# A conditioned sequence model on eight cores: the local rotation frame in the scan, key stacks by transposing DMA, and a split MLP product

**Trace summary.** One profiled execution on the slowest core, in us unless ns is written; L12 is line 12 of the kernel. 1 busy time (PEld: TensorE's weight loads), 2 busy tenths in 40 slices (PEclk: granted clock), 3 DMA queues, 4 the chain that ended last, 5 costly groups with the idle time before them and its releaser, 6 DMA issues.

```text
span 255.8 us, 4003 instructions; the slowest of 8 cores (248.9 to 255.8 us)
## 1 busy us (share of the span) xinstructions
PE 221.8 (87%) x1492; PEld 154.1 (60%) x1492; DVE 180.1 (70%) x413; ACT 117.2 (46%) x192; POOL 91.5 (36%) x121
## 2 busy tenths in 40 slices
PE   8885953995799999969999886789999989999994
PEld 3644832894599978958969642534344434454883
DVE  5889769397899668988979897699888870013112
ACT  5126061500595383556395652502665668941110
POOL 4489687106499950366604253105000000001000
PEclk9887977698599999999999999689999999999989
DMA  6899940000000000000000000091000000000001
GB/s 159 217 286 300 327 157 0 0 0 3 0 3 13 0 0 3 0 0 3 0 3 1 0 4 0 0 302 37 3 0 4 1 3 1 3 0 0 3 0 41
DMA packets 6851, 11.98 MB, mean 47 GB/s; under 512 B 1008, under 2 KB 4272, under 8 KB 6832
## 3 DMA queue, kind: packets, MB, share of 16 engines
q1 hardware_dynamic: 6832, 11.73, 15.4%
HBM read 11.38 MB, written 0.26 MB: 46 GB/s over the span
## 4 chain that ended last, share of the span: by engine, by line
PE 43%; DVE 32%; DMA 8%; issue 6%; SPq 4%; ACT 3%; POOL 2%; POOLq 0%; DVEq 0%; ACTq 0%
DMA v_all<-in_L_cond_W 8%; DVE pmax L1111 7%; PE P L1691 6%; PE P L1679 5%; PE P L1519 5%; PE P L1762 4%; PE P L1656 4%; DVE xn L732 4%; PE P L1507 3%; PE P L1485 3%; PE P L1536 3%; PE P L1770 2%; PE P L1437 2%; DVE x_tok L766 2%; DVE bn L712 2%
## 5 line engine op out<-in xcount | busy, mean ns | idle before, releaser
L1111 DVE TENSOR_REDUCE pmax<-P 128x1 f32<-128x512 f32 x64 | 41.7, 685 | 4.6 <-PE P L1656 4.5
L1412 ACT ACTIVATE s_buf<-P 128x1024 f32<-128x1024 f32 x32 | 32.8, 1024 | 25.1 <-PE P L1679 24.5
L1447 PE MATMUL P<-ones_bf 128*128 128x512 bf16 x112 | 34.6, 430 | 1.4 <-DVE ones_bf L789 1.1
L1656 PE MATMUL P<-work,q_st 96*128 96x512 bf16 x64 | 25.3, 401 | 4.4 <-DVE pmax L1111 3.3
L1437 PE MATMUL P<-ident,xn 128*128 128x128 f32 x52 | 9.9, 318 | 16.1 <-DVE xn L732 12.5
L516 POOL TENSOR_TENSOR nrm<-nrm,epsilons 128x2 f32<-128x2 f32 x5 | 2.0, 401 | 59.7 <-DVE nrm L721 59.7
L1447 PEld LDWEIGHTS P<-ones_bf 128*128 128x128 bf16 x112 | 12.1, 112 | 15.3 <-issue 5.6
L1691 PE MATMUL P<-s_buf,v_all 128*32 128x256 f32 x256 | 20.2, 391 | 0.1
L1679 PE MATMUL P<-q_st,work 98*128 98x256 bf16 x128 | 19.4, 273 | 0.0
L1519 PE MATMUL P<-w_hi,h_hi 128*128 128x256 f32 x64 | 19.4, 303 | 0.0
L1437 PEld LDWEIGHTS P<-ident,xn 128*128 128x128 f32 x52 | 6.7, 160 | 19.9 <-issue 15.4
(11 more groups left out here) (214 smaller groups left out, 504.8 us busy)
## 6 DMA issues: line engine op xcount, KB each, us to landing
v_all<-in_L_cond_W SPq DMA_DIRECT2D x2, 1024.0 KB, 21.8
work<-in_L_cond_Wm SPq DMA_DIRECT2D x2, 768.0 KB, 10.3
work<-in_L_cond_adaln_w SPq DMA_DIRECT2D x1, 1536.0 KB, 19.1
s_buf<-in_L_cond_w_w SPq DMA_DIRECT2D x2, 704.0 KB, 6.3
x_tok<-in_x SPq DMA_DIRECT2D x1, 768.0 KB, 12.5
w_qkv<-in_L_cond_qkv_w SPq DMA_DIRECT2D x1, 768.0 KB, 20.7
s_buf<-in_L_cond_w_w SPq DMA_DIRECT2D x1, 640.0 KB, 8.0
work<-in_gate_bias SPq DMA_DIRECT2D x1, 512.0 KB, 10.2
```

The lines of the kernel that those rows point to most:

```text
L1111: v.tensor_reduce(out=pmax[:, m, hd, t, half:half + 1], in_=bank, axis=AX.X, op=ALU.max).then_inc(bank_used, 1)
L1412: a.activation(probs[:, b % (PV_LAG + 1), :], (P01, P23)[b % 2][:, :], ACT.Exp).then_inc(p_ready, 1)
L1447: mm(bank, ones_bf[:, :], ones_bf[:, :].unsqueeze(1).to_broadcast([P, BANK // P, P]), start=True, stop=True)
L1656: return mm(bank, q_st[0:SP_ROWS, h, t * P:(t + 1) * P], k_st[0:SP_ROWS, h, half * BANK:(half + 1) * BANK], start=True, stop=True)
```

**Old kernel.**

| | before |
|---|---|
| median time | 257.17 us |
| profiled execution, its own time | 257.63 us |
| its span (slowest core) | 255.8 us |
| spans of the 8 cores | 248.9 to 255.8 us |
| granted TensorE clock, die 0 and die 1 | 0.945, 0.941 |
| busy: PE, DVE, ACT, POOL | 221.8, 180.1, 117.2, 91.5 us |

**Task.**

```
# block 0, on all 1024 tokens of the sequence (D = 256, state 64 complex)
u  = LN(x) * (1 + scale_a) + shift_a
s_t = Lam_bar * s_(t-1) + B_bar u_t             # S5: a complex linear recurrence in t
x  = x + gate_a * (2 Re(C s) + D u)
h  = gelu(((LN(x) * (1+scale_c) + shift_c) * (1+scale_ff) + shift_ff) @ W1 + b1)   # 1024 wide
x  = x + gate_ff * (h @ W2 + b2)
# block 1, 16 heads of 16
q, k, v = (RMS(x) * (1+scale_msa) + shift_msa) @ qkv_w
q, k = rope(RMS(q) * lnq_w), rope(RMS(k) * lnk_w)
x  = x + gate_msa * (softmax(q k^T / 4) v @ proj_w + proj_b)
m  = RMS(x) * (1+scale_mlp) + shift_mlp
x  = x + gate_mlp * ((silu(m @ w1) * (m @ w3)) @ w2)   # 704 wide
```

**Patch.**

- The sine and cosine tables are made for one chunk (258 tokens) and used by all four: the scan's state is turned at each chunk's end by a 128x128 product on TensorE (`carry`). GpSimd's share of the tables is gone. The two turns of a chunk are one instruction each.
- The loads come in another order and in smaller pieces; W1 and W2 come ahead of the second block's modulation weights.
- The gate of the feed-forward block multiplies its output (`ff_residual`), no longer W2. The first chunk's first product runs in full fp32 (`hidden_first`). The core's own tokens are chunk 1. GpSimd's two subtractions for the low parts are cut in pieces of 512 columns and wait until certain norms have been applied.
- RMS norms take one squared sum with `tensor_tensor_reduce`, and one GpSimd operation in place of two.
- The stacks of three key units out of four are made by DMA transposes from SBUF; each head there has 128 columns in place of 96, and the ones of the two extra rows come with them. The queries and the last keys still go by TensorE. The last unit computes its keys ahead of its values. Two units' Newton roots are taken together.
- 10 maxima in place of 8 stand ahead, 5 in place of 9 are carried before the first block, and the first blocks have 1, 1, 2, 3, 3 and 2 in place of 2 each. The first group's two rows of shifts are made by TensorE and ScalarE and not by a DMA.
- Half of the attention output is transposed and projected during the blocks.
- The MLP's gate and value products are split in high and low parts (three products). The last 64 gate and 64 value columns share one tile; without padding, 11 tile products are left of 12. Its result leaves in two banks and two stores.
- The filler products that keep TensorE busy multiply zeros and not ones, in other numbers.

```diff
...
-EARLY_QUADS = 1
-EARLY = EARLY_QUADS * QD * OT
-CARRY = 9
-EARLY_CUTS = (2, 4, 4, 6)
+EARLY = 10
+CARRY = 5
+BLOCK_MAXIMA = (1, 1, 2, 3, 3, 2)
 RATE = 2
...
+        turns, at = carve(s5_buf, at, [P, 2, TW])
+        cosT, sinT = turns[:, 0, :], turns[:, 1, :]
+        iota, at = carve(s5_buf, at, [P, TW])
...
+        OWN_AT = 1
+        PICKS = (1, 0, 2, 3)
+
...
+            d(b_T, A["b_T"]).then_inc(ld_bt, 16)
+            d(x_tok[:, tok(1), :], x_rows[:, tok(1), :]).then_inc(ld_x1, 16)
+            d(w_mod[:, :, 2 * D:3 * D], rows("L0_cond_Wm")[:, :, 2 * D:3 * D]).then_inc(ld_moda, 16)
             d(pos_i[:, :], A["pos"]).then_inc(ld_pos, 16)
-            d(row_gate.rearrange("p a d -> p (a d)"), A["gate_bias"].partition_broadcast(P)).then_inc(ld_rows, 16)
-            d(x_tok[:, OT:, :], x_rows[:, OT:, :]).then_inc(ld_x, 16)
+            d(c_T, A["c_T"]).then_inc(ld_ct, 16)
+            d(x_tok[:, 2 * OT:, :], x_rows[:, 2 * OT:, :]).then_inc(ld_x, 16)
             d(w_mod[:, :, 3 * D:], rows("L0_cond_Wm")[:, :, 3 * D:]).then_inc(ld_mods, 16)
             d(w_cond, rows("L0_cond_Wc")).then_inc(ld_mods, 16)
+            d(row_gate.rearrange("p a d -> p (a d)"), A["gate_bias"].partition_broadcast(P)).then_inc(ld_rows, 16)
+            d(w_ff1, rows("L0_cond_W1")).then_inc(ld_w1, 16)
+            d(w_ff2, rows("L0_cond_W2")).then_inc(ld_w2, 16)
             d(w_ada, rows("L1_cond_adaln_w")).then_inc(ld_ada, 16)
             d(out_bias[:, :, :].rearrange("p a d -> p (a d)"), A["out_bias"].partition_broadcast(P)).then_inc(ld_brow, 16)
-            d(w_ff1, rows("L0_cond_W1")).then_inc(ld_w1, 16)
-            d(w_ff2, rows("L0_cond_W2")).then_inc(ld_w2, 16)
             d(w_qkv[:, :, :], rows("L1_cond_qkv_w")).then_inc(ld_blk, 16)
             d(w_proj[:, :, :], rows("L1_cond_proj_w")).then_inc(ld_blk, 16)
...
+            sp.wait_ge(tails_set, 2)
+            for u in STACKED:
+                sp.wait_ge(low_done, u + 1)
+                for a in range(OT):
+                    nc.sync.dma_start_transpose(stack_of(u, a, slice(0, P), 0, NH), split[:, u % 2, a * NH * P:(a + 1) * NH * P]).then_inc(STACKED[u], 16)
+
...
-            gated(w_ff2, 1, FC)
...
+                        if kind == "mlp":
+                            own_residual(j)
+                        st(v.tensor_tensor_reduce(out=xn[z][:, j, :], in0=src, in1=src, scale=1.0 / D, scalar=RMS_EPS, op0=M, op1=AD,
+                                                  accum_out=nrm[:, z, 1, j:j + 1]))
...
             def ff_residual(c):
                 dve.wait_ge(ff_out_ready, c + 1)
+                dve.wait_ge(gates_done, 1)
+                v.tensor_tensor(out=ff_gated[:, :, :], in0=FF_OUT.rearrange("p (a d) -> p a d", a=OT),
+                                in1=gate[:, 1, :].unsqueeze(1).to_broadcast([P, OT, D]), op=M).then_inc(ff_out_taken, 1)
                 dve.wait_ge(x_biased, c + 1)
-                residual(chunk(c), FF_OUT, x_upd, c + 1)
+                dve.wait_ge(ff_out_taken, c + 1)
+                xx = chunk(c)
+                v.tensor_tensor(out=xx, in0=xx, in1=ff_gated[:, :, :], op=AD).then_inc(x_upd, 1)
+                dve.wait_ge(x_upd, c + 1)
...
                 reach(dve, z_ready, c)
-                st(v.tensor_tensor(out=s_cos, in0=BU_BANK[:, 0:CH], in1=cosT[:, tb], op=M))
-                st(v.tensor_tensor(out=s_sin, in0=BU_BANK[:, CH:], in1=sinT[:, tb], op=M))
+                st(v.tensor_tensor(out=s_turned, in0=bu_bank(c).rearrange("p (z n) -> p z n", z=2), in1=turns[:, :, 0:CH], op=M))
                 st.wait()
-                st(v.tensor_tensor(out=s_in, in0=s_cos, in1=s_sin, op=AD))
+                st(v.tensor_tensor(out=s_in, in0=s_turned[:, 0, :], in1=s_turned[:, 1, :], op=AD))
                 st.wait()
-                init = 0.0 if c == 0 else s_y[:, c - 1, CH - 1:CH]
-                st(v.tensor_tensor_scan(s_y[:, c, :], decay, s_in, init, M, AD))
+                reach(dve, turned, c)
+                st(v.tensor_tensor_scan(s_y[:, c, :], decay, s_in, 0.0 if c == 0 else carried(c), M, AD))
                 st.wait()
                 reach(dve, s5_out_ready, c - 1)
-                z = s_z[:, c % 2, :].rearrange("p (z n) -> p z n", z=2)
-                st(v.tensor_tensor(out=z[:, 0, :], in0=s_y[:, c, :], in1=cosT[:, tb], op=M))
-                v.tensor_tensor(out=z[:, 1, :], in0=s_y[:, c, :], in1=sinT[:, tb], op=M).then_inc(z_ready, 1)
-
-
-            v.memset(ones_bf[:, :], 1.0).then_inc(ones_set, 1)
+                v.tensor_tensor(out=s_z[:, c % 2, :].rearrange("p (z n) -> p z n", z=2), in0=s_y[:, c, :].unsqueeze(1).to_broadcast([P, 2, CH]),
+                                in1=turns[:, :, 0:CH], op=M).then_inc(z_ready, 1)
...
+                w = (w_g1, w_g3)[i]
+                v.tensor_copy(wg_hi[i], w).then_inc(wg_parted, 1)
+                dve.wait_ge(wg_parted, 2 * i + 1)
+                v.tensor_tensor(out=wg_lo[i], in0=w, in1=wg_hi[i].bitcast(F32), op=SU).then_inc(wg_parted, 1)
 
...
+                    stacked(act, u - 2)
+                a.activation(slot_view(u)[:, :, high_slots(u), :], rows_of(ra[:, u % 2, :]).unsqueeze(2).to_broadcast([P, OT * NH, 3, DH]),
+                             ACT.Copy).then_inc(qsstep, 1)
 
             def mid_part(u):
 
@@ -1314,30 +1423,29 @@
...
+            def carry(c):
+
+                pe.wait_ge(turn_w, 4)
+                pe.wait_ge(sstep, SCAN_STEPS * c)
+                mm(carried(c), rot_w, s_y[:, c - 1, CH - 1:CH], start=True, stop=True).then_inc(turned, 1)
...
+            def hidden_first(lo, hi):
+
+                pe.wait_ge(u_ready, KD * (GR["ff", 0] + 1))
+                for p in range(lo, hi):
+                    reach(pe, gelu_done, p - 1)
+                    for z in range(2):
+                        m = 2 * p + z
+                        at = p % 2 * BANK + z * CH
+                        for k in range(KD):
+                            ins = mm(P23[:, at:at + CH], w_ff1[:, k, m * P:(m + 1) * P], u_first[:, k, :], start=(k == 0), stop=(k == KD - 1))
+                    ins.then_inc(h_ready, 1)
...
+            def last_unit(cols, at, done):
+
+                u = UNITS - 1
+                pe.wait_ge(u_ready, KD * (GR["k", chunk_of(u)] + 1))
+                pe.wait_ge(qn_done, u)
+                pe.wait_ge(v_copied, OT * keys_before(u))
+                for j in range(OT):
+                    for k in range(KD):
+                        ins = mm(P67[:, at + j * D:at + (j + 1) * D], u_k[chunk_of(u) % 2][:, k, j * P:(j + 1) * P], w_qkv[:, k, cols],
+                                 start=(k == 0), stop=(k == KD - 1))
+                ins.then_inc(done, 1)
...
-            pe.wait_ge(gelu_done, HP * NCH)
-            stack_T(2)
-            stack_T(3)
-            stack_T(4)
-            norm_T("k", 3)
-            stack_T(5)
...
+            def shift_rows(m):
+
+                pe.wait_ge(mstep, SHIFT_STEPS * (m + 1))
+                for i in range(QD * OT):
+                    ins = nc.tensor.transpose(T_BANK[SP_ROWS:ST_ROWS, :].bitcast(BF16)[:, i * P:(i + 1) * P], shifts[:, i::QD * OT], ident_bf[:, :])
+                ins.then_inc(rows_T, 1)
...
+            def part_T(bank, k):
+
+                pe.wait_ge(bank_used, STREAM_AT["out", 1] + 1)
+                for j in range(OT):
+                    ins = nc.tensor.transpose(bank[:, j * P:(j + 1) * P], attn[:, j, k * P:(k + 1) * P], ident[:, :])
+                return ins
+
+            def project(j, k):
+
+                return mm(proj_bank(j), u_k[0][:, k, j * P:(j + 1) * P], w_proj[:, k, :], start=(k == 0), stop=(k == KD - 1), skip_group_check=True)
 
...
+                    if b in PROJ_AT:
+                        pe.wait_ge(w_gated, 2)
+                        pe.wait_ge(bank_used, STREAM_AT["part", 0] + 1)
+                        if b == PROJ_AT[1]:
+                            pe.wait_ge(bank_used, STREAM_AT["out", NQ - 2] + 1)
+                        project(PROJ_AT.index(b), 0)
...
             def gates_and_values(p):
 
                 reach(pe, gm_done, p - 1)
                 for m in (2 * p, 2 * p + 1):
                     at = p % 2 * BANK + m % 2 * OWN
-                    for bank, wt in ((P23, w_g1), (P67, w_g3)):
-                        for k in range(KD):
-                            ins = mm(bank[:, at:at + OWN], wt[:, k, m * P:(m + 1) * P], u_k[1][:, k, :], start=(k == 0), stop=(k == KD - 1))
+                    out = (P23[:, at:at + OWN], P67[:, at:at + OWN])
+                    w_at = slice(m * P, (m + 1) * P)
+                    kinds = 2 if m < MC - 1 else 1
+                    for k in range(KD):
+                        pe.wait_ge(um_high, k + 1)
+                        for i in range(kinds):
+                            mm(out[i], wg_hi[i][:, k, w_at], u_hi[0][:, k, :], start=(k == 0), stop=False)
+                            mm(out[i], wg_lo[i][:, k, w_at], u_hi[0][:, k, :], start=False, stop=False)
+                    for k in range(KD):
```

(84 more changed lines are left out.)

858 lines of the change are left out of this document (449 added, 409 removed).

**After the run.** Faster: a run takes 13.0% less time than it did.

The kernel with the change takes 223.57 us (median of 11 runs, 223.29 to 224.39) against 257.45 us (10 runs): a ratio of 0.870, 95% interval [0.868, 0.872], 33.9 us off where 23.5 were forecast, and below the stated range of 226 to 245. In two of the profiles shown here some cores ran at a lower granted clock (about 0.85); they are left out wherever cores are compared.

A forecast was written before the change was run, and what follows sets the result against it. No single engine was taken to bound the kernel; four stretches were summed: front 12, feed-forward and keys 4, maxima and attention 2.5, tail 5, together 23.5 us off 257.2, to about 234 us, range 226 to 245.

The forecast's parts named there:

- the front: Serial chain up to the feed-forward stretch: three long VectorE pieces, earlier load, shorter scan and free waits give 12 us off.
- the earlier load and the shorter scan: In the front: weight load ahead of the second block's weights and GpSimd's tables dropped, 3 us off.
- three VectorE pieces: In the front: single VectorE operations beside GpSimd's work, 14.3 us together, shrink to about 5.
- The new waits take nothing back: In the front: holding GpSimd's subtractions back costs nothing of the 12 us gain.
- Stacks and maxima: Feed-forward and key stretch: six of ten stacks moved, 4 us off; before and in attention: maxima and shift rows, 2.5 off.
- slow DMA transposes: Keys: early maxima and attention wait some 20 us or more, about 258 us; chances within 2% 0.05, slower 0.04.
- The tail: Gate and value products 11.37 to 8.2 us, 3 off; early half projection, shorter norm, split end 2 more: 5 off.

**Why the prediction was wrong.**

The direction was right. The time was 223.6 us where 234 was forecast, with 226 to 245 as the range: the gain was 33.9 us and not 23.5. The main cause of the measured gain is the front, up to the feed-forward block's first output product, which came 19.2 us earlier on the slowest core (80.5 to 61.3 us) where 12 had been forecast; behind it 14.9 us were gained where 11.5 had been. With the scan's side work and the old order of loads, the late norm of the first chunk and GpSimd's whole subtractions all put back, the kernel took 250.6 to 253.7 us, 27 to 30 more than with the change. That kernel also showed that the two gains are independent: with the output product at 91.5 us it took the same 160.4 us from there to its end as the kernel with the change, against 175.3 before.

- **The step that failed: the front would give 12 us, of which the earlier load and the shorter scan only 3.** The part up to the fourth scan was sized from its waits on the chain and from one of its long operations, together about 6 us. It gave 14.1: the fourth scan begins at 37.0 us in place of 51.1. What the sum missed has two parts.
  - The tables of sines and cosines are side work, done by VectorE and GpSimd between the links of the chain. With seven VectorE and eighteen GpSimd operations of that kind put back on scratch, and the old order of loads, the third scan began at 39.4 us (median of the cores) against 30.0 with the change and 38.1 before: enough to take the whole lead at that point away. The loads alone are the small part: moved in the kernel before, they cut the first scan to the second from 11.4 us on the slowest core to 8.2 and left the median of the output product at 76.4 against 76.8 us.
  - The first scan itself begins 5.3 us earlier on the slowest core (22.57 to 17.27 us) and 7.5 by the medians (23.4 to 15.9). On the slowest core the product that it takes in was ready at 17.4 us before and at 17.2 after, but VectorE formerly worked the scales of the output matrix and another chunk's statistics first; by the medians that product came earlier too (18.5 to 14.8 us). The forecast had no term for this, and no run put it back: in the kernel with the side work put back the first scan began at 17.7 us. That kernel lost its time between the first scan and the third (21.7 us, against 14.2 with the change and 14.7 before). So how the 14.1 us divide between the removed side work, this order and the loads in smaller pieces stays open.
- **What had no term either: the first chunk's norm no longer waits for the scan's end.** With the core's own tokens as chunk 1, the first feed-forward norm begins at 36.05 us, ahead of the fourth scan, in place of 58.46. Put back behind the steps that pick the core's own tokens out of the four chunks, it made the kernel 6.4 to 7.9 us slower. The change was listed, but not asked what order it made possible.
- **GpSimd's operations beside VectorE's: right in mechanism.** The three VectorE pieces of 5.07, 4.59 and 4.64 us beside GpSimd's large ones were forecast to shrink to 5 together. With GpSimd's subtractions whole and without their waits the kernel took 234.0 us, 10.4 more: a scan of 0.76 us took 4.99 and a norm of 0.73 took 5.33, each beside a GpSimd operation of 4.51 us that had begun 0.07 us earlier. The Trainium skill, page "SBUF — State Buffer", section "SBUF: two separate sides", says that the two engines share a pair of ports and that whichever holds it keeps it for its whole instruction. This trace agrees: both VectorE operations ended only after the GpSimd one had, by 0.6 and 0.9 us.
- **"The new waits take nothing back" is not settled, but a cost stands in that part that the sum put at nothing.** No run took the waits away alone. With the first chunk's norm after those four picks, and the subtractions whole and without waits, the way from the fourth scan to the output product took 35.6 us (median) and not the 29.4 of the kernel before. So something new in the kernel costs some 6 us there; whether it is the first chunk in full fp32 or the new order, no run says. With the norm early and the subtractions in pieces it takes 23.9. That the 5.2 us gained in this part on the slowest core came so near the forecast's 6 is luck: a large gain and a large cost nearly cancel.
- **Stacks and maxima: 9.6 us gained up to the first scores and 1.1 lost in the blocks, 8.5 where 6.5 were forecast.** This rests on the two traces alone; no run took these parts one by one, so how it divides stays open. The danger that was named, slow DMA transposes, did not come: six took 4.9 us each from issue to landing, and TensorE waited 0.6 us for them once. The Trainium skill, page "Advanced Engine Details and Errata", section "X-Bar Transpose (TRN2)", says that such transposes are as fast as regular DMAs. Here one transpose moves 512 KB by its shape (128x2048 bf16), and plain loads of 640 KB landed after 8.1 us and one of 704 KB after 5.0, so nothing here contradicts it.
- **The tail: right.** The 66 split gate and value products take 8.2 us (8.2 forecast) in place of 11.37, and the whole tail 6.4 us less (5 forecast).
- **A suspect that fell:** the fillers' zeros. With ones in their place the kernel took 224.2 us, 0.7 more. The granted clock rose (slowest core's mean 0.935 to 0.977) as TensorE's waits for norms, 12.5 us before, went away; that the one made the other was not tested by itself.

**What to carry to other kernels.**

A chain of waits prices what stood on it; work that keeps an engine busy between its links delays them too, so a change that removes or reorders such work is sized by its stage's events (here the start of each scan), not by its entry in the chain. Compare the first of these events as well: here 5.3 of 14.1 us were gained before the first scan began, and a run that puts work back behind that point cannot show them. Ask of each reordering which first operation no longer needs the last one. Where GpSimd's large operations delay VectorE, see what stands beside them: cutting them up alone moved the same delay to other operations, while cutting them and making them wait was worth 10.4 us.

**What the runs showed that was not expected.**

- Cutting GpSimd's operations in four in the kernel before shortened a held VectorE operation from 4.90 to 2.62 us and left the front as it was, since operations of 0.16 us beside the next pieces took 1.04 and 1.18 us.
- An in-order engine can carry a delay to work that has nothing to do with it. With GpSimd's tables put back, ScalarE waited 10.49 us for rotary angles, with the scan's columns behind them, and the kernel was 15 to 18 us slower where 4 to 8 were expected.
- Eight fp32 products of 128x256 took 3.75 us at a granted clock of 0.50, after TensorE had idled 2.78 and 1.26 us, and 1.97 us at a granted clock of 1.00, after it had been busy. These are its two clock levels, 1.2 and 2.4 GHz. So waits like these were paid again in the products behind them.
- A delay in the front goes through nearly unchanged: in the kernel with the change and in the six made from it, with output products at 61.3 to 91.5 us, the slowest core needed 160.4 to 161.8 us from there.
